# Four chunks of returned expert rows are added by VectorE inside layer B, not by GpSimd

## The diff under test

GpSimd no longer runs the second `add_rows` of the first round's second half. VectorE's `combine(1, c)`, which existed for other chunks, takes its place for chunks c = 4 to 7 (12 to 15 of sixteen), in the four places where `added_stats` of these chunks stood; `combine` ends with the same statistics. One wait is extended to its first call.

```diff
@@ gpsimd
             gather(1, 0, PT)
             add_rows(1, 0)
             gather(1, PT, HT)
-            add_rows(1, 1)
             scatter(2)
@@ combine
-                if c == 0:
+                if c == 0 or (q, c) == (1, PART_CHUNKS):
                     dve.wait_ge(residual_added, g.tiles_done)
@@ after_add(n)
                     if n == 14:
-                        added_stats(12)
+                        combine(1, 4)
...
                     if n == 18:
-                        added_stats(14)
+                        combine(1, 6)
@@ after_features(n)
                     if n == 14:
-                        added_stats(13)
+                        combine(1, 5)
...
                     if n == 18:
-                        added_stats(15)
+                        combine(1, 7)
```

## What the kernel has to compute

```python
x = x + _L0_attn_a_ref(_layernorm(x, axis=-1), ...)     # "layer A": gated scan
x = x + _L0_ffn_ref(_layernorm(x, axis=-1), ...)        # first round of experts
x = x + _L0_attn_b_ref(_layernorm(x, axis=-1), ...)     # "layer B": causal linear attention
x = x + _L0_ffn_ref(_layernorm(x, axis=-1), ...)        # second round of experts

def _L0_ffn_ref(x, ...):                                # 8 experts, the top 2 of each token
    ...
    gate_scores, expert_idx = jax.lax.top_k(gate_logits, TOP_K)
    routing_weights = jax.nn.softmax(gate_scores, axis=-1)
    ...
    # out = sum over a token's two experts of weight * expert(token)
    return x + out.reshape(B, S, D)
```

## Where the time went without the edit

| what | value |
|---|---|
| three runs | 1012.47, 997.13, 1010.09 us (median 1010.09) |
| the profiled execution | 998.89 us; its span 997.2 us, mean granted clock 0.91 |
| busy, share of the span | PE 77%, DVE 58%, ACT 56%, POOL 58% |
| granted clock, 475 to 500 us | 0.80 |
| granted clock, 500 to 525 and 525 to 550 us | 1.00, 1.00 |
| GpSimd, the four chunks of `add_rows(1, 1)` | 472.99 to about 492.5 us |
| GpSimd after that | nothing until 633.51 us (a scatter that had waited 141.0 us for VectorE's slots) |
| VectorE line 1261, one operation | 0.95 us at 478.87; 0.17 us at 530.35 |
| TensorE line 868, x32 | 1.94 us at 482.47; 1.08 us at 526.52 |

### Its profile

One profiled execution on the slowest core, in us unless ns is written; L12 is line 12 of the kernel. 1 busy time (PEld: TensorE's weight loads), 2 busy tenths in 40 slices (PEclk: granted clock), 3 DMA queues, 4 the chain that ended last, 5 costly groups with the idle time before them and its releaser, 6 DMA issues.

```text
span 997.2 us, 22371 instructions
## 1 busy us (share of the span) xinstructions
PE 770.3 (77%) x6527; PEld 597.9 (60%) x6528; DVE 579.0 (58%) x1712; ACT 563.1 (56%) x1379; POOL 579.3 (58%) x619
## 2 busy tenths in 40 slices
PE   0956854699998779898799997898896999878600
PEld 0534422599897666565466664566496898777500
DVE  5695695233335647868767768867734433444532
ACT  0325624477576457576488865886565677545300
POOL 5400777777477797887700000477773656777774
PEclk9977887799999989899799999999988999989955
DMA  8950111466565411111000000011243555545542
GB/s 250 369 222 4 50 53 51 132 184 187 154 186 163 135 62 52 33 33 52 4 1 3 2 2 2 31 52 52 88 136 95 158 177 164 167 138 153 159 142 76
DMA packets 80199, 104.03 MB, mean 104 GB/s; under 512 B 14409, under 2 KB 67553, under 8 KB 78433
## 3 DMA queue, kind: packets, MB, share of 16 engines
q1 hardware_dynamic: 60688, 66.08, 20.9%
q0 software_dynamic: 16384, 33.59, 11.0%
q10 hardware_dynamic: 3024, 3.09, 1.1%
HBM read 46.09 MB, written 56.62 MB: 103 GB/s over the span
## 4 chain that ended last, share of the span: by engine, by line
PE 51%; POOL 16%; DVE 12%; issue 11%; ACT 5%; DMA 2%; ACTq 1%; DVEq 0%; POOLq 0%; SPq 0%
PE ps L727 15%; PE ps L739 14%; POOL tok_rows L523 12%; PE ps L847 4%; PE ps L718 3%; PE ps L868 3%; POOL got L538 3%; PE ps L852 2%; PE ps L799 1%; DVE t_rows L1670 1%; DVE stats L1378 1%; DMA x<-in_L_attn_a_x 1%; PE ps L879 1%; PE ps L707 1%; DVE yq L1389 1%
## 5 line engine op out<-in xcount | busy, mean ns | idle before, releaser
L523 POOL DMA_INDIRECT tok_rows<-t_rows,slot x192 | 187.6, 977 | 250.5 <-DVE slot L1517 192.6
L538 POOL DMA_INDIRECT got<-exp_rows,slot x256 | 246.9, 964 | 97.7 <-issue 86.3
L1078 ACT ACTIVATE hT<-ps,w1s 128x256 f32<-128x256 f32 x336 | 140.9, 470 | 122.5 <-PE ps L727 121.1
L727 PE MATMUL ps<-tT,w1s 128*128 128x256 f32 x672 | 182.5, 396 | 33.1 <-issue 26.4
L739 PEld LDWEIGHTS ps<-w2T,hT 128*128 128x128 f32 x1344 | 180.9, 196 | 11.9 <-issue 3.1
L739 PE MATMUL ps<-w2T,hT 128*128 x1344 | 182.5, 280 | 1.1 <-ACT hT L1078 0.4
L1550 DVE TENSOR_TENSOR o_sb<-ps,b_all 128x256 f32<-128x256 f32 x168 | 71.4, 425 | 162.0 <-PE ps L739 151.4
L727 PEld LDWEIGHTS ps<-tT,w1s 128*128 128x128 f32 x672 | 119.1, 198 | 47.6 <-issue 29.1
L1670 DVE TENSOR_TENSOR t_rows<-ps,causal 128x1024 f32<-128x1024 f32 x64 | 78.2, 1221 | 39.4 <-PE ps L847 39.0
L1542 DVE COPY w1s<-w1T 128x258 f32 x168 | 56.8, 338 | 71.5 <-issue 59.3
L868 PE MATMUL ps<-t_rows,vx 128*32 128x128 f32 x2048 | 70.9, 280 | 21.0 <-DVE t_rows L1670 17.8
(11 more groups left out here) (193 smaller groups left out, 1194.4 us busy)
## 6 DMA issues: line engine op xcount, KB each, us to landing
ts<-tok_rows SPq DMA_DIRECT2D x168, 128.0 KB
exp_rows<-o_sb SPq DMA_DIRECT2D x168, 128.0 KB
tok_rows<-got SPq DMA_DIRECT2D x13, 1024.0 KB, 13.4
got<-exp_rows,slot POOLq DMA_INDIRECT x256, 2.5
out_x<-x SPq DMA_DIRECT2D x8, 512.0 KB, 4.3
tok_rows<-t_rows,slot POOLq DMA_INDIRECT x192, 2.2
got<-in_L_ffn_w ACTq DMA_DIRECT2D x1, 1024.0 KB, 13.9
tok_rows<-got,slot POOLq DMA_INDIRECT x64
```

Of the source, the lines that this page charges most:

```text
L523: pool.indirect_dma_start(tok_rows[g.bank], bass.IndirectOffsetOnAxis(ap=slot[:, k, t:t + 1], axis=0), row_of(q, i), None).then_inc(scatte ...
L538: pool.indirect_dma_start(got[:, k, t % HT, :], None, exp_rows[g.bank], bass.IndirectOffsetOnAxis(ap=slot[:, k, t:t + 1], axis=0)).then_in ...
L727: last = nc.tensor.matmul(ps[:, 2 + b, c * SLOTS:(c + 1) * SLOTS], w1s[:, j, c * P:(c + 1) * P], tT[:, b, :], start=True, stop=True)
L1078: last = nc.scalar.activation(hT[:, b, c, :], ps[:, 2 + b, c * SLOTS:(c + 1) * SLOTS], ACT.Gelu, bias=w1s[:, j, HID + c:HID + c + 1])
```

## Forecast, written ahead of the run

Layer B was taken as bound by a ring: TensorE waits for VectorE's masks, VectorE for TensorE's scores. 8.8 us added less 8.8 us regained, plus 1 us for the clock, was placed at 1008 us, range 996 to 1018.

## Measured

Slower: a run takes 1.1% more time than it did.

| | before | changed |
|---|---|---|
| median of 19 runs | 1009.47 us | 1013.41 us |
| lowest to highest | 997.13 to 1012.54 us | 1006.06 to 1015.73 us |
| profiled span | 997.2 us | 1012.4 us |
| mean granted clock | 0.910 | 0.902 |

The ratio to the kernel before is 1.0112, 95% interval 1.0086 to 1.0137: the change made the kernel about 1.1% slower. The ratio compares fast runs with fast runs and cannot be redone from this table, which doesn't tell them apart and whose medians are only 3.94 us (0.4%) apart. The time lies in the forecast range, but it moved where no movement had been forecast.

What follows compares the result with a forecast made beforehand.

Steps and rivals of the forecast that it cites:

- the forecast of no change: Whole kernel: 1008 us, chance 0.92 of ending within 2% of the kernel before.
- a small addition for a lower clock: Behind the new TensorE gaps in steps 14 and 18, somewhat shorter than 4.05 us: the lower clock adds +1 us.
- the strongest way to a slower end: Steps 14 and 18 each drop the clock as step 10 did, 3 to 4 us more each, about 1016 us.
- my sum: Whole kernel: 8.8 us added less 8.8 us regained, nothing, with +1 us for a lower clock.
- The regained time: Step 10 falls from 19.11 to about 10.8 us without GpSimd's additions, 8.3 us back, perhaps 0.5 us at step 11.
- about 1 us each: Step 10 of the kernel before: VectorE's tiny operations took about 1 us each under the four GpSimd chunks.
- The added work: Steps 14 and 18, ahead of the second mask: two VectorE calls each, 4.4 us a step after idle time, 8.8 us.
- So no transfer is waited for: Steps 14 and 18: the gathers end at 473 us, long before step 14, so no wait for transfers.
- The rival that only the amount of VectorE's work counts: With one chunk in each of steps 12, 13, 14 and 16: ratio still 1.006 to 1.011; no chance given.
- The rival that the new work is hidden: Steps 14 and 18, with GpSimd's additions kept: VectorE's additions are hidden, ratio 1.000 to 1.003; no chance given.

Runs made afterwards that it cites:

- the second measurement: The changed kernel unaltered, measured once more on the chip that ran the kernel with eight matmuls in the gap: ratio 1.0096 to the kernel before, median 1012.81 us.

## Review

### Why the forecast of no change was wrong

**The main cause.** The four chunks cost more in their new place than they cost on GpSimd, because each pair of chunks (two stand in layer B's step 14 and two in step 18) holds TensorE idle for 3.92 us and TensorE then goes on at the lower of its two clocks, 1.2 instead of 2.4 GHz. With TensorE kept busy in these gaps by eight matmuls on constants whose results nobody reads, and VectorE's work as it was, the two steps and the one behind them became 6.86 us shorter (14.83, 14.83 and 11.28 us instead of 16.36, 19.34 and 12.10 us), with the granted clock at 1.00 instead of 0.90, 0.70 and 0.92. The ratio to the kernel before went from 1.0096 on the same chip (1.0061 to 1.0131) to 1.0025 (0.9998 to 1.0053), so the lower clock behind these gaps makes up about 0.7 of the 1.0 to 1.1% by which the changed kernel is slower.

**The step that failed: "a small addition for a lower clock".** I had seen the clock fall behind a gap of 4.05 us in the kernel before, reckoned the new gaps somewhat shorter, and gave the whole matter 1 us without working it out. The gap measured 3.92 us, hardly shorter, and the 32 matmuls behind it took 1.94 and 1.93 us instead of 1.08 us. The term was 6.9 us. The case that I had named as the strongest way to a slower end, both steps at the lower clock for 3 to 4 us each and 1016 us in all, is the mechanism that occurred. Its total was sized well, its split was not (1.53 us for step 14, 5.33 us for step 18 and the one behind it), and it belonged in the sum, since the one gap of this length that I had read showed it. The forecast of 1008 us also hid the sign: my sum said 1 us more, but 1008 lies 1.5 us below the median before.

**The regained time, forecast as 8.3 us in step 10 and perhaps 0.5 us behind it, because GpSimd's additions slow VectorE down: right, slightly small.** Without them steps 10 and 11 took 10.68 and 9.05 us instead of 19.11 and 10.35 us, 9.7 us less. With the additions left out altogether the kernel took 993.6 us and 0.9917 of the time before (0.9888 to 0.9945), so this gain is real and was kept. The mechanism shows in VectorE's small operations: `mean<-sv` took 0.95 us while GpSimd's additions ran and 0.18 us without them, while the mask, which reads PSUM, took 1.22 us in both. My "about 1 us each" was too much said: of the small operations in that step some took 0.6 to 1.2 us and others 0.16 to 0.19 us. Part of the 9.7 us seems to have come through the clock, too: behind the 4.05 us gap the 32 matmuls took 1.94 us and the scores 2.09 us, against 1.08 and 1.14 us in step 10 of the changed kernel, and VectorE waited 2.73 us instead of 1.27 us for the scores that step 11 begins with. No run parts the two. The Trainium skill, page "SBUF — State Buffer", section "SBUF: two separate sides", says that VectorE and GpSimd share one pair of ports as an exclusive lock that is held for a whole instruction, and that a VectorE instruction takes it when it runs in a mode with two ports or, against a GpSimd instruction that reads SBUF, has two inputs in SBUF. The rows agree for the product of two SBUF tiles `qz<-zc,qk` (1.08 us beside GpSimd's additions, 0.42 us without) and for the mask; in which mode `mean<-sv` ran is not shown.

**The added work, forecast as four calls of 2.45 us less 0.51 us of idle time in each step, 8.8 us: nearly right.** A chunk's eight operations took 2.31 us. The second mask came 8.32 us behind the first instead of 4.23 us, 4.09 us more in each of two steps, 8.2 us. Nothing else behind the mask took it up: with the clock kept up a step took 14.83 us, which is 10.74 + 4.09.

**"So no transfer is waited for": right.** VectorE's additions ran without a wait, and GpSimd was idle in these steps.

**The sum.** For steps 10 to 19: 9.7 us less for GpSimd, 8.2 us more for VectorE, 6.9 us more for the clock, and 0.3 us more in step 17 (which stayed when the clock was kept up), which together is near 5.6 us; the masks that bound these steps say 120.79 - 115.19 = 5.6 us. The ratio says about 11 us (1.1% of 1009 us, with an interval from 9 to 14 us).

**What stays open.** The steps explain 5.6 of the 11 us that the ratio gives (5.3 of 9.7 us in the second measurement). The remainder of 4 to 6 us is not the clock of these three steps: with the clock kept up the step lengths up to step 19 are 1.3 us below those of before, and the ratio is still 1.0025, 3.8 us above what they say. With one chunk a step, with no additions at all and with GpSimd's additions left in place, steps and ratio differ by 0.5, 1.4 and 2.7 us, where the intervals reach some 3 to 5 us to either side. No cause of the remainder is shown. Steps 20 to 24 of the changed kernel took 4.3 us more than in the one trace of the kernel before (step 21: 14.81 instead of 13.37 us), with the same TensorE gap of 2.52 us and a lower clock behind it. But the kernel without any additions, which is the fastest, has 14.82 us there too, and the one with eight matmuls in the gaps has 13.36 us; and the trace of before is of one of its faster executions (998.89 us, median 1009.47 us). No run tells whether the change alters the odds of this loss. The two profiled spans are 15.2 us apart, and 4.4 us of that lie ahead of step 10, where both kernels run the same instructions: a single trace of each does not fix a difference of a few us outside the steps that were compared.

**The rival that only the amount of VectorE's work counts** is out: with the same four chunks added by VectorE, but one each in steps 12, 13, 14 and 16, the kernel took 998.55 us and 0.9943 of the time before (0.9916 to 0.9970). TensorE's gaps around the chunk of step 13 were 0.71 and 0.80 us, the matmuls behind them kept 1.08 us, and that step grew by 1.26 us only, since VectorE had been idle for 1.29 us ahead of the features and for 0.61 us behind the mask. **The rival that the new work is hidden** is out too: with GpSimd's additions left in place and VectorE's work done besides them, the kernel took 1.0207 of the time before (1.0154 to 1.0261), and the two steps and the one behind them were 17.7 us longer.

### What to carry to other kernels

When work is put on an engine that another one waits for, work out not only the time that it adds but the idle gap that it leaves on TensorE, and look in the trace for a gap of that length and for what the matmuls behind it took; a gap of 3.9 us cost up to 5.3 us on top of itself here. The same work in four small pieces, each in a step of its own with idle time of the engine to take up part of it, turned a loss of 1.1% into a gain of 0.6%. And an engine that nobody waits for can still hold up its neighbour: read the durations of the neighbour's operations with and without it.

### What the runs showed of the hardware that was not expected

- The same gap had different prices, and no run shows why. Behind 3.92 us of idle time TensorE lost 1.53 us in step 14 and 4.51 us in step 18, with 0.82 us more in step 19, and nearly the same in a second trace (16.18 and 19.33 us for the steps). With GpSimd's additions in place as well, the gap of 3.80 us cost step 14 as much as step 18 (19.04 and 19.08 us).
- A gap of 2.52 us in step 21 was followed by slow matmuls in the changed kernel (1.22 us for a group that took 0.71 us before, 2.09 us for scores that took 1.14 us) and by quick ones in the kernel before, with the same instructions. In six of the eight traces of this case step 21 took 14.8 us, in two 13.4 us. In five of the six the slow matmuls begin behind this gap; in the sixth, of the kernel with fourteen matmuls in its earlier gaps, they begin one gap earlier, behind 1.77 us of idle time, where a weighing takes 1.81 us; in all the others it takes 1.08 us there. The Trainium skill, page "TensorE: Matmul & The Clock Gate", section "HAM oscillation — how this bites in real kernels", tells of a kernel in which TensorE's waits for transfers between bursts of matmuls let its clock fall again and again. The traces agree that the clock falls behind waits, here waits for VectorE: at 3.80 to 4.05 us each time that it was looked at, at 2.5 us in five traces and not in two, and once at 1.77 us. So in this case the length of the gap alone did not decide it. TensorE in step 21, the kernel before and then the changed one:

```profile
610.13 0.71 PE L879 MATMUL ps<-wb,yq 128*128 128x128 f32 x4 [2.52 <-DVE yq L1693]
610.78 1.14 PE L847 MATMUL ps<-qx,qk 32*128 32x512 f32 x8
...
620.10 1.22 PE L878 MATMUL ps<-wb,yq 128*128 128x128 f32 x4 [2.52 <-DVE yq L1692]
621.25 2.09 PE L846 MATMUL ps<-qx,qk 32*128 32x512 f32 x8
```

- Matmuls whose results nobody reads were enough to keep the clock at 1.00, and both steps then had exactly the same length, 14.83 us.
